# Router logits by streamed tokens, a last norm tile by tile, another order of router copies and exponentials, and unread identity turns in a two-layer transformer kernel

**Profiler page.** One profiled execution on the slowest core, in us unless ns is written; L12 is line 12 of the kernel. 1 busy time (PEld: TensorE's weight loads), 2 busy tenths in 40 slices (PEclk: granted clock), 3 DMA queues, 4 the chain that ended last, 5 costly groups with the idle time before them and its releaser, 6 DMA issues. The chain is left out here.

```text
span 2514.3 us, 30694 instructions
## 1 busy us (share of the span) xinstructions
PE 2260.2 (90%) x10175; PEld 1634.5 (65%) x10176; DVE 1183.7 (47%) x1942; ACT 741.8 (30%) x1287; POOL 676.3 (27%) x572
## 2 busy tenths in 40 slices
PE   6997999899999999999999999999968875999970
PEld 4673444357787798988789898877745444566640
DVE  3444888565555443434544434444755852111114
ACT  4223666323322222222322222222223221212211
POOL 1003666452225321212222111212621312000016
PEclk9998999988999999999999999999988876999985
DMA  6636765322326533333344332335533316212225
GB/s 268 236 144 186 216 166 144 119 76 101 132 100 223 193 144 136 111 134 133 145 183 147 127 133 112 133 142 187 206 122 115 109 46 241 79 63 67 67 77 178
DMA packets 115838, 354.58 MB, mean 141 GB/s; under 512 B 9680, under 2 KB 10064, under 8 KB 99280
## 3 DMA queue, kind: packets, MB, share of 16 engines
q1 hardware_dynamic: 92320, 284.64, 33.4%
q0 software_dynamic: 16080, 54.28, 6.0%
q10 hardware_dynamic: 7360, 14.68, 1.5%
HBM read 236.43 MB, written 117.00 MB: 141 GB/s over the span
## 5 line engine op out<-in xcount | busy, mean ns | idle before, releaser
L1323 POOL TENSOR_TENSOR e_w_lo<-e_w_raw,e_w_hi 128x512 fp32r<-128x512 f32 x192 | 262.5, 1368 | 942.5 <-ACT e_w_hi L1540 942.4
L1384 PE MATMUL e_h<-e_x_hi,e_w_hi 128*128 128x512 f32 (+1 forms) x1024 | 364.9, 356 | 28.2 <-DVE e_w_lo L1651 16.3
L1385 PE MATMUL e_h<-e_x_lo,e_w_hi 128*128 128x512 f32 (+1 forms) x1024 | 361.9, 353 | 0.0
L1386 PE MATMUL e_h<-e_x_hi,e_w_lo 128*128 128x512 f32 (+1 forms) x1024 | 361.8, 353 | 0.0
L1661 DVE CAST e_g_hi<-e_g_raw 128x640 fp32r<-128x640 f32 (+1 forms) x192 | 98.6, 514 | 543.7 <-ACT e_g_raw L1532 543.0
L1423 PE MATMUL e_y<-e_w_hi,e_g_hi 128*128 128x512 f32 x832 | 330.1, 397 | 2.8 <-POOL e_w_lo L1323 2.5
L1424 PE MATMUL e_y<-e_w_lo,e_g_hi 128*128 128x512 f32 x832 | 324.8, 390 | 0.0
L1425 PE MATMUL e_y<-e_w_hi,e_g_lo 128*128 128x512 f32 x832 | 324.3, 390 | 0.0
L1532 ACT ACTIVATE e_g_raw<-e_h,e_b_sb 128x512 f32<-128x512 f32 (+1 forms) x256 | 155.8, 608 | 457.7 <-PE e_h L1386 445.2
L1384 PEld LDWEIGHTS e_h<-e_x_hi,e_w_hi 128*128 128x128 f32 x1024 | 194.9, 190 | 60.8 <-issue 15.1
L1540 ACT ACTIVATE e_w_hi<-e_w_raw 128x512 fp32r<-128x512 f32 x192 | 121.4, 632 | 370.9 <-PE e_y L1425 364.9
(11 more groups left out here) (308 smaller groups left out, 3087.8 us busy)
## 6 DMA issues: line engine op xcount, KB each, us to landing
e_w_raw<-in_w SPq DMA_DIRECT2D x96, 1024.0 KB, 6.9
dispatch<-e_bproj SPq DMA_DIRECT2D x8, 4096.0 KB, 17.9
qk_parts<-a_parts SPq DMA_DIRECT2D x16, 1024.0 KB, 4.3
ctx_t<-in_wmod SPq DMA_DIRECT2D x12, 1024.0 KB, 9.7
e_wgu<-in_wgu SPq DMA_DIRECT2D x8, 1408.0 KB, 16.6
a_stacks<-qk_parts SPq DMA_DIRECT2D x20, 512.0 KB, 8.0
dispatch<-zero_rows POOLq DMA_DIRECT2D x10, 1024.0 KB, 11.0
ctx_t<-dispatch SPq DMA_DIRECT2D x8, 1280.0 KB, 7.5
```

Source lines behind the costliest of these rows:

```text
L1323: pool.tensor_tensor(w2l[:, c % 2, :], w2_raw[:, c // GROUP % 2, c % GROUP, :], w2h[:, c % 2, :].bitcast(F32), ALU.subtract).then_inc(w2_s ...
L1384: pe.matmul(out, wh[:, c, :], xh[:, c, rows], start=(c == 0), stop=False)
L1385: pe.matmul(out, wh[:, c, :], xl[:, c, rows], start=False, stop=False)
L1386: mm = pe.matmul(out, wl[:, c, :], xh[:, c, rows], start=False, stop=(c == KC - 1))
```

**Starting point.**

- time, median of 3 (lowest to highest): 2508.66 us (2508.02 to 2513.73)
- profiled execution: time, span: 2515.98 us, 2514.3 us
- busy over the span: TensorE, VectorE, ScalarE, GpSimd: 90%, 47%, 30%, 27%
- granted TensorE clock, whole span: 0.94
- granted clock 1980 to 2000, 2040 to 2060, 2080 to 2100, 2100 to 2120 us: 0.66, 0.69, 0.50, 0.57
- granted clock 540 to 560, 600 to 620 us (first layer): 0.67, 1.00
- context products of the second layer, batches 0 to 3: 13.97, 15.88, 13.97, 16.05 us
- scores of batch 2 end, router of batch 1 ends, scores of batch 3 end: 1976.9, 1990.9, 2031.4 us

**Computes.**

```python
# second layer; x is (4, 512, 512), per batch:
h = _layernorm(x) * (1 + ca) + sa
scores = jnp.einsum('bci,bcj->bij', h, h); weights = softmax(scores)
x = x + ga * jnp.einsum('bij,bcj->bci', weights, h)
h = _layernorm(x) * (1 + cb) + sb
router_logits = jnp.einsum('bsh,he->bse', h, Wr)      # E = 8 experts
topk_w, topk_idx = jax.lax.top_k(softmax(router_logits), 2)
...
h2 = silu(g) * u                                      # per chosen expert
y = jnp.einsum('besi,eih->besh', h2, Wd)
x = x + gb * out
```

**Modification.**

- Router: the weight (128x8) becomes the stationary operand and the turned tile streams as 128 columns. The logits come out as 8 rows by 512 tokens; ScalarE copies them, four small turns bring them back, and ScalarE copies them again.
- Second layer, ScalarE: router copies of tiles 0 and 1 go ahead of the next batch's exponentials, those of 2 and 3 between and behind them.
- Last batch, VectorE: gate, add, statistics and both norm passes go tile by tile; the count of the batch before follows the first context bank on TensorE.
- `occupy` issues turns of the identity into a PSUM bank that nobody reads before it is overwritten: 40 before the first scores, 20 before the first probability turns, 12 and 60 around the last count, 20 at the start of the experts.

```diff
--- before.py
+++ after.py
@@ -95,6 +95,11 @@
         names = [n for n in self.sems if n.startswith(prefixes)]
         self.nc.clear_and_free_semaphores([self.sems.pop(n) for n in names])
         self.nc.all_engine_barrier()
+    def occupy(self, pe, bank, count):
+        for _ in range(count):
+            pe.transpose(bank, self.ident[:, :], self.ident[:, :])
     def mod_tile(self, layer, which, batch):
@@ -917,27 +922,55 @@
             act.activation(self.h_tile(b, i), tile_of(self.k.x, b * TB + i), ACT.Identity, scale=self.rstd[:, i:i + 1],
                            bias=self.bias[:, i:i + 1]).then_inc(self.centered, 1)
+    def first_pass(self, dve, b, i):
+        t = b * TB + i
+        mean = self.k.early_mean[:, t:t + 1] if b < self.early else self.mean_var[:, i, 0:1]
+        if b >= self.early:
+            dve.wait_ge(self.var_done, self.count_x(b, i + 1))
+        dve.scalar_tensor_tensor(out=self.h_tile(b, i), in0=tile_of(self.k.x, t), scalar=mean,
+                                 in1=self.mod[:, 1, :], op0=ALU.subtract, op1=ALU.mult).then_inc(self.scaled, 1)
+    def second_pass(self, dve, b, i):
+        t = b * TB + i
+        rstd = self.k.early_rstd[:, t:t + 1] if b < self.early else self.rstd[:, i:i + 1]
+        dve.wait_ge(self.scaled, self.count(b, i + 1))
+        dve.scalar_tensor_tensor(out=self.h_tile(b, i), in0=self.h_tile(b, i), scalar=rstd, in1=self.mod[:, 2, :],
+                                 op0=ALU.mult, op1=ALU.add).then_inc(self.h_ready, 1)
...
+    def root_of(self, act, b, i):
+        act.wait_ge(self.var_done, self.count_x(b, i + 1))
+        act.activation(self.sd[:, i:i + 1], self.mean_var[:, i, 1:2], ACT.Sqrt, bias=self.k.eps[:, 0:1]).then_inc(self.sd_done, 1)
+    def begin_tile(self, dve, b, i):
+        x = tile_of(self.k.x, b * TB + i)
+        dve.tensor_tensor(x, x, self.delta[:, i, :], ALU.add).then_inc(self.added, 1)
+        dve.wait_ge(self.added, self.count_x(b, i + 1))
+        dve.bn_stats(self.stats[:, i, :], x).then_inc(self.stats_done, 1)
+        dve.wait_ge(self.stats_done, self.count_x(b, i + 1))
+        dve.bn_aggr(self.mean_var[:, i, :], self.stats[:, i, :]).then_inc(self.var_done, 1)
+        self.first_pass(dve, b, i)
+    def end_tile(self, dve, b, i):
+        roots = self.before + b - self.early + i + 1
+        dve.wait_ge(self.sd_done, roots)
+        dve.reciprocal(self.rstd[:, i:i + 1], self.sd[:, i:i + 1]).then_inc(self.rstd_done, 1)
+        dve.wait_ge(self.rstd_done, roots)
+        self.second_pass(dve, b, i)
     def scale(self, pool, b):
         self.wait_mod(pool, b)
@@ -963,7 +996,11 @@
         self.w = place("w", KC, E)
         self.h_t = place("h_t", 2, KC, P)
         self.t_psum, self.l_psum = banks or (k.ps(f"{name}_t_psum", [P, 2, KC, P], st),
-                                             k.ps(f"{name}_l_psum", [P, TB, E], st))
+                                             k.ps(f"{name}_l_psum", [P, TB * P], st))
+        self.l_t = place("l_t", TB * P)
+        self.turned = self.t_psum[:, 0, 0, 0:TB * E].rearrange("p (t e) -> p t e", t=TB)
+        self.l_copied, self.l_turned = k.sem("router_l_copied"), k.sem("router_l_turned")
         self.t_full, self.t_taken, self.tile_routed, self.logits_taken = (
             k.sem("router_t_full"), k.sem("router_t_taken"), k.sem("router_tile_routed"), k.sem("router_logits_taken"))
@@ -979,7 +1016,7 @@
         def logits_of(i):
             pe.wait_ge(self.t_taken, self.count(b, i + 1))
             for c in range(KC):
-                mm = pe.matmul(self.l_psum[:, i, :], self.h_t[:, i % 2, c, :], self.w[:, c, :],
+                mm = pe.matmul(self.l_psum[0:E, i * P:(i + 1) * P], self.w[:, c, :], self.h_t[:, i % 2, c, :],
                                start=(c == 0), stop=(c == KC - 1))
             mm.then_inc(self.tile_routed, 1)
@@ -987,23 +1024,32 @@
             pe.wait_ge(self.norm.h_ready, self.norm.count(b, i + 1))
             pe.wait_ge(self.t_taken, self.count(b, max(i - 1, 0)))
+            if i == 0:
+                pe.wait_ge(self.logits_taken, self.before + b)
             for c in range(KC):
                 mm = pe.transpose(self.t_psum[:, i % 2, c, :], self.norm.h_tile(b, i)[:, c * P:(c + 1) * P], self.k.ident[:, :])
             mm.then_inc(self.t_full, 1)
-            if i == 0:
-                pe.wait_ge(self.logits_taken, self.before + b)
-            else:
+            if i > 0:
                 logits_of(i - 1)
         logits_of(TB - 1)
-    def scalar(self, act, b):
+        pe.wait_ge(self.l_copied, self.before + b + 1)
         for i in range(TB):
+            mm = pe.transpose(self.turned[:, i, :], self.l_t[0:E, i * P:(i + 1) * P], self.k.ident[0:E, 0:E])
+        mm.then_inc(self.l_turned, 1)
+    def scalar(self, act, b, tiles=range(TB)):
+        for i in tiles:
             act.wait_ge(self.t_full, self.count(b, i + 1))
             act.wait_ge(self.tile_routed, self.count(b, max(i - 1, 0)))
             act.copy(self.h_t[:, i % 2, :, :], self.t_psum[:, i % 2, :, :]).then_inc(self.t_taken, 1)
+        if TB - 1 not in tiles:
+            return
         act.wait_ge(self.tile_routed, self.count(b, TB))
-        act.copy(self.logits[:, bass.ds(b * TB, TB), :], self.l_psum[:, :, :]).then_inc(self.logits_taken, 1)
+        act.copy(self.l_t[0:E, :], self.l_psum[0:E, :]).then_inc(self.l_copied, 1)
+        act.wait_ge(self.l_turned, self.before + b + 1)
+        act.copy(self.logits[:, bass.ds(b * TB, TB), :], self.turned).then_inc(self.logits_taken, 1)
     def wait_h_free(self, dve, b):
@@ -1121,7 +1167,7 @@
         router = RouterPass(k, st, "r0", "gate_w", norm, logits, banks=(
             hb[:, 1:3, :].rearrange("p a (c n) -> p a c n", c=KC),
-            y[:, 4, 0:TB * E].rearrange("p (t e) -> p t e", t=TB)))
+            y[:, 4, :]))
         cp = y[:, 4, :].rearrange("p (a n) -> p a n", a=2)
         early_shared = [norm.h[:, :, :], x_raw[:, 0:TB, :], norm.h[:, :, :]]
         early_rows = [late_rows, spare_rows]
@@ -1363,7 +1409,9 @@
                             pe.wait_ge(router.t_taken, TB)
                     elif c in (None, 1):
-                        if not first:
+                        if first:
+                            pe.wait_ge(router.logits_taken, 1)
+                        else:
                             pe.wait_ge(gelu_done, 2 * STEPS * v)
                     else:
@@ -2169,6 +2217,9 @@
                             route.count(pe, b - 2)
                 def body(b, last):
+                    if b == 0:
+                        wait_free(pe, "probT", 0, b)
+                        k.occupy(pe, ps[:, 0, 0:P], 20)
                     pe.wait_ge(prob_done, KC * b + KC)
                     for c in range(KC):
                         wait_free(pe, "probT", c, b)
@@ -2181,16 +2232,20 @@
                             mm = pe.matmul(ps[:, i, :], h_t[:, c, i * P:(i + 1) * P], prob_t[:, c, :],
                                            start=(c == 0), stop=(c == KC - 1))
                         mm.then_inc(full[i], 1)
+                        if last and i == 0:
+                            route.count(pe, b - 1)
                     if not last:
                         turn_and_score(b + 1)
-                    else:
-                        route.count(pe, b - 1)
                     router.tensor(pe, b)
+                k.occupy(pe, ps[:, 0, 0:P], 40)
                 turn_and_score(0)
                 for b in range(B):
                     body(b, b == B - 1)
+                k.occupy(pe, router.l_psum[:, 0:P], 12)
                 route.count(pe, B - 1)
+                k.occupy(pe, router.l_psum[:, 0:P], 60)
             @block.scalar
             def _(act):
@@ -2199,8 +2254,8 @@
                         wait_full(act, "hT", c, b)
                         act.copy(h_t[:, c, :], ps[:, c, :]).then_inc(free[c], 1)
-                def exponentials(b):
-                    for n in range(KC):
+                def exponentials(b, banks=range(KC)):
+                    for n in banks:
                         act.wait_ge(negated, KC * b + n + 1)
                         act.activation(prob[:, n, :], ps[:, n, :], ACT.Exp, bias=neg[:, n:n + 1],
@@ -2221,13 +2276,22 @@
                         if b + 1 >= EARLY:
                             norm1.root(act, b + 1)
                         take_turned(b + 1)
-                    norm2.root(act, b)
                     if not last:
-                        exponentials(b + 1)
+                        norm2.root(act, b)
+                        router.scalar(act, b, (0, 1))
+                        exponentials(b + 1, (0, 1))
+                        router.scalar(act, b, (2,))
+                        exponentials(b + 1, (2, 3))
+                        router.scalar(act, b, (3,))
                     else:
+                        for i in range(TB - 1):
+                            norm2.root_of(act, b, i)
+                        router.scalar(act, b, (0, 1))
```

(36 more changed lines are left out.)

**Estimate beforehand.** The prediction took TensorE in the second layer's attention to sit between two waits that the router makes. Its terms, 10 + 6.4 + 3 + 2, came to about 21 us, so 2488 us, range 2478 to 2500.

**Effect.** The edit saved 0.91% of the run time.

The changed kernel takes 2485.3 us (median of 4, 2481.74 to 2488.89) against 2508.34 us (2503.13 to 2513.73): a ratio of 0.9909, 95% interval 0.9886 to 0.9933. The profiled execution has a span of 2487.3 us against 2514.3, and a granted TensorE clock of 0.961 against 0.94.

The account below looks back on a forecast made before the run.

Parts of the forecast that it names:

- Routers of batches 1 and 2: Second layer's attention: with copies 0 and 1 ahead of the exponentials, these routers end 4.5 and 3.4 us sooner.
- the chain behind the router: Second layer: VectorE's chain for the next batch starts from the same router copy and moves with it; no separate size.
- Batch 0: Second layer's attention, first batch: gains nothing, as its router copies now hold the exponentials back.
- Tail: Behind the second layer's last batch: norm starts at the first context bank, logits near 2078.5 instead of 2084.9, 6.4 us.
- First layer: Matmuls behind each router: streaming saves 2 to 3 us each time, copy and turns add some 1.5; net 2 us.
- Warm first expert tiles: Start of the last experts: unread turns fill waits and warm the first tiles, giving 2 us.
- In front of the first context product: Second layer's first scores: unread turns that mostly fill waits give 1 us.
- Context products: Second layer's last context product: gives about 2 us if the 128-column stream keeps the clock up.
- The feared case: Both layers: first-layer stalls (4 x 1.5 us), probability turns 3 to 4 us late, 60 turns outlasting their wait; 2517 us; slower 0.03.

**Why the prediction was right, and where it was not.**

**Total.** 2488 us was predicted (2478 to 2500), 2485.3 measured. The sign and size came out, but two of its terms missed by some 2 to 3.5 us in opposite directions, and a gain of 1.5 us stood in none. That the sum comes so near is in part luck.

**Main cause.** Two waits of TensorE are shortened, and its clock is kept up behind the first layer's routers. Each of the three was shown by taking its part back alone. The new order on ScalarE, with the router's copies ahead of the exponentials, shortens the routers of batches 1 and 2 of the second layer from 26.4 to 17.7 us; with the old order put back they take 25.4. The last norm by tiles shortens the stretch from the last context product to the last count from 23.4 to 16.8 us; with the whole norm put back it takes 22.2. The streamed router keeps TensorE's clock up in the first layer and saves 5.5 us there; with the old form put back the stretch is 117.7 us again, as before, instead of 112.2. These are 20.8 us in all. The medians of the three kernels with one part taken back are 6.7 to 7.8 us above that of the changed one, with intervals that overlap its own; by the ratios they are 4 to 5 us above it. So the sizes rest on the stretches and not on the medians.

**Routers of batches 1 and 2: 4.5 and 3.4 us predicted, 5.2 and 3.5 measured.** The step was to see that TensorE stood 4.66 and 3.00 us for a copy that ScalarE made behind four exponentials, and that the router then ran at half clock. (The prediction put the context product of 16.05 us behind the wait of 4.66; it stands behind the one of 3.00, and the product behind the other took 13.97.) It was right also that the chain behind the router follows: from the copy of batch 1's logits to the next batch's turns it takes 22.7 us, and took 22.6. Streaming without the new order leaves the wait of 4.66 us and gains 0.7 us of the 8.7. Streaming is not what shortens these routers: with the old form and the new order they take 17.1 us. Its use in the second layer shows behind the last of them (see the probability turns below).

**Batch 0: no gain predicted, 0.3 us measured** (9.14 to 8.88 us from the first router turn to the first probability turn). The copies now stand ahead of the exponentials, and so does the table load of 1.28 us for them, which ran earlier in ScalarE's idle time.

**Tail: 6.4 us predicted, 6.7 measured** (from the end of the last context product to the last count). Starting the norm when the first context bank is taken is worth 5.5 of them: with the whole norm put back alone the stretch took 22.2 us instead of 16.8. (Among the kernels that keep the norm by tiles it varies from 15.2 to 17.6.) The other 1.2 us come from the rest of the change; the streamed router put alone into the kernel before brought the stretch from 23.4 to 21.7 us.

**First layer: 2 us predicted, 5.5 measured.** This term was mis-sized, and its cost above all. The copy and the small turns were priced at 1.5 us for each router, 6 us in all, as if the old routers had run at full clock. The first router does pay that (7.3 us instead of 5.7), but the old ones behind it ran partly at half clock themselves. They took 9.6, 6.8 and 6.5 us, and the streamed ones take 8.9, 7.3 and 7.3, so that the four pay 2.3 us together. The saving was put at 2 to 3 us behind each router, from some 6 us of matmuls 0.43 us apart instead of 0.23. These stretches lasted 4 to 5 us, and the saving is 7.8 us in all, or 1.9 for each router. The Trainium skill, in "TensorE: Matmul & The Clock Gate", section "What's actually happening", says that the throttled clock is the default and that activity releases it. The traces agree as far as waits go: in the kernel before, eight turns behind a wait of 10.0 us took 1.94 us instead of 1.04. They also show that the busy column alone does not tell the clock: from 540 to 560 us the kernel before was busy for 18.2 of 20 us at a clock of 0.67 and the changed one for 14.7 of 20 at 0.91. In both the clock had fallen at a wait of 1.57 us ahead of that router; with 128 streamed columns in place of 8 it was back within the router.

**Warm first expert tiles: 2 us predicted, none measured.** The first tile's product fell from 4.30 to 2.63 us, but from the last count to the sixth tile it takes 62.8 us, and took 62.4. The loads bound that stretch, as far as the traces show: rows of later tiles are queued among seven weight loads of 1.4 MB, and the fifth tile is turned 32.1 us after the first of these loads of rows was issued, 33.0 before the change and 32.0 without the unread turns. Without any unread turns the stretch is 61.0 us, and the kernel takes 2488.0 us, ratio 0.9902 (0.9881 to 0.9923) against 0.9909 (0.9886 to 0.9933): the unread turns as a whole show no effect on the time. In front of the first context product they do show, where 1 us was predicted: from the first turn of the second layer to that product it takes 23.7 to 24.6 us in the four kernels with them and 25.9 to 26.7 in the four without. For the kernels before and after, 26.7 and 24.6, this is 2.1 us.

**Context products: 2 us predicted for the last one, 1.6 measured** (16.05 to 14.42 us, and the 14.42 hold about 0.4 us of count matmuls that stood behind the product before). In the five kernels with the streamed router the last product ran at full clock each time; of the three with the old form one did as well (13.97 us). So streaming is the likely cause, but three traces do not show it. The products of batches 1 and 2 vary between 13.97 and 15.7 us even with the streamed router, and little of that reaches the time, as TensorE waits for VectorE behind them.

**Probability turns: nothing predicted, 1.5 us measured.** At full clock they take 1.97 us instead of 3.65 behind the last router, in every kernel that streams, and the last product starts 2.9 us behind the first turn instead of 4.4. The prediction has no term for this. Behind the router of batch 1 the same turns gain nothing: from the copy of its logits to the next context product it takes 4.7 us before and after, as ScalarE has other work (2.56 us) ahead of its copies of the turned probabilities, and TensorE now waits 2.86 us there.

**The other side.** The feared case (exponentials held back, turns that outlast the waits, a stalled first layer) would have given 2517 us. The exponentials are held back, but their probabilities are ready before the router ends in batches 1 and 2; and the 60 turns took 6.7 us at full clock, in a wait of over 19. At half clock they would have fitted as well: 20 of them took 4.50 us there, which makes an estimate of 13.5 us for 60.

**Open.** The profiled executions differ by 27.0 us and the medians by 23.0. Of the 27.0, 20.8 lie in the three stretches named as the main cause, and 0.4 are lost again in the start of the experts. 2.1 lie in front of the first context product, 0.3 in the router of batch 0, and 3.2 between the last probability turns and the end of the last context product. About 1.0 lies elsewhere and is not explained. All this compares one trace of each kernel; over the whole second-layer attention two traces of the same code differed by 3 us.

**What to carry to other kernels.**

When an engine serves two customers in order, look whether the one whose product is needed first comes first: here four exponentials stood ahead of a copy that TensorE waited for, and swapping them took 7.7 us off two routers with no instruction added. Here matmuls that moved only 8 columns cost most behind themselves, in full-size matmuls that then ran at half clock; swapping the operands, so that the long side streams, paid even with a copy and a turn back added (5.5 us over four routers). Before warming an engine for a stretch, check what its next wait is: where loads bound it, the time came back as a wait (2.51 us at the fifth expert tile).

**What was not expected of the hardware.**

- A TensorE that the profile shows as busy is not one that keeps its clock: 18.2 of 20 us busy came with a granted clock of 0.67. Four unread turns ahead of each tile's 8-column matmuls held the clock at 1.00 behind three of four such routers (0.83 without them, in two of the stretches), but not behind a wait of 1.57 us.
- Streaming wide does not bring a fallen clock back at once: behind a wait of 4.66 us the streamed router still ran its first two tiles at half clock (1.88 and 1.87 us instead of 1.04).
- Where ScalarE's automatic table load runs depends on what stands ahead of the exponential that needs it: before it lay behind the square root, in idle time (1968.28 us, with the exponential at 1978.80); with a copy put between, it ran behind the copies at 1971.64 us and held the exponentials for its 1.28 us:

```profile
1970.55 1.07 ACT L1046 COPY a_r_h_t<-r_t_psum 128x512 f32<-128x512 f32 x2 [10.82 <-PE r_t_psum L1031]
1971.64 1.28 ACT L2261 ACT_TABLE_LOAD   x1
1972.94 0.69 ACT L2261 ACTIVATE a_prob<-a_psum,a_neg_max 128x512 f32<-128x512 f32 x1
```

The Trainium skill, in "ScalarE: Activation LUTs", section "What ACT_TABLE_LOAD costs", gives about 1283 ns for the load itself; the trace agrees with 1.28 us. It adds about 1380 ns of drain to it; here the exponential starts 0.02 us after the load ends (1971.64 + 1.28 = 1972.92, and 1972.94), so no drain is seen.
